# Bias of the final experts as a one-row product in the bank

### Which function is being tuned?

```python
exp_in  = jnp.einsum('tec,th->ech', dispatch, xt)              # 8 experts x 512 slots x 256
exp_out = jnp.einsum('ech,efh->ecf', exp_in, W) + b[:, None, :]
out     = jnp.einsum('tec,ecf->tf', combine, exp_out)          # combine holds the gate
x       = x + jnp.tanh(g_ffn[1]) * out
```

### What was edited?

The bias is loaded as one row on one partition instead of on all 128. Each chunk gets a third product into the same bank, ahead of the two others: a row of ones (1 row, 128 columns) against the bias row (1 row, 256 columns). VectorE no longer writes the sum of product and bias to a buffer of its own (`yb`, which goes); one operation reads the bank, multiplies by the gate and adds the row. TensorE's wait for a free bank goes by that operation.

```diff
     def weights(sp, e):
         sp.dma_start(w[e][:], T["W1"][e].rearrange("(h p) n -> p h n", p=P)).then_inc(done, 16)
-        sp.dma_start(bias[e][:], T["b1"][e].partition_broadcast(P)).then_inc(done, 16)
+        sp.dma_start(bias[e][0:1, :], T["b1"][e:e + 1]).then_inc(done, 16)
...
         def result(e, c):
-            nc.vector.scalar_tensor_tensor(y[e % 4][:, c, :], yb[e % 2][:, c, :], rows[e][:, c, D + 2:D + 3],
+            dve.wait_ge(y_ps, e * ST + c + 1 if e == 0 else e * ST + c // 2 * 2 + 2)
+            nc.vector.scalar_tensor_tensor(y[e % 4][:, c, :], place(e, c), rows[e][:, c, D + 2:D + 3],
                                            rows[e][:, c, 0:D], ALU.mult, ALU.add).then_inc(y_s, 1)
-        def chunk(e, c):
-            dve.wait_ge(y_ps, e * ST + c + 1)
-            nc.vector.tensor_tensor(yb[e % 2][:, c, :], place(e, c), bias[e][:], ALU.add).then_inc(yb_s, 1)
-            dve.wait_ge(yb_s, e * ST + c + 1)
-            result(e, c)
-
-        def pair(e, j):
-            dve.wait_ge(y_ps, e * ST + 2 * j + 2)
-            nc.vector.tensor_tensor(yb[e % 2][:, 2 * j:2 * j + 2, :], ps[4 + e % 2 * 2 + j][:].rearrange("p (c d) -> p c d", c=2),
-                                    bias[e][:].unsqueeze(1).broadcast_to([P, 2, D]), ALU.add).then_inc(yb_s, 2)
-            dve.wait_ge(yb_s, e * ST + 2 * j + 2)
-            for c in (2 * j, 2 * j + 1):
-                result(e, c)
...
         for e in range(1, EXPERTS):
-            pair(e, 0)
-            pair(e, 1)
+            for c in range(ST):
+                result(e, c)
...
         def product(e, c):
+            nc.tensor.matmul(place(e, c), ones[0:1, :], bias[e][0:1, :], start=True, stop=False)
             for h in range(HALVES):
                 ins = nc.tensor.matmul(place(e, c), rT[e % 2][:, h, c * P:(c + 1) * P],
-                                       w[e][:, h, :], start=(h == 0), stop=(h == HALVES - 1))
+                                       w[e][:, h, :], start=False, stop=(h == HALVES - 1))
             ins.then_inc(y_ps, 1)
...
             if e >= 2:
-                pe.wait_ge(yb_s, (e - 2) * ST + 2 * j + 2)
+                pe.wait_ge(y_s, (e - 2) * ST + 2 * j + 2)
             if e == 1:
-                pe.wait_ge(yb_s, 2 * j + 2)
+                pe.wait_ge(y_s, 2 * j + 2)
```

More of the change, by code:

```diff
@@ L2296, in first_choice_stage @@
     bias = S["b_1"] + [sb(f"g_b{i}", [P, D]) for i in range(4, EXPERTS)]
-    yb = two("g_yb", [P, ST, D])
+    ones = S["ones"]
     y, idx = [sb(f"g_y{i}", [P, ST, D]) for i in range(4)], [sb(f"g_idx{i}", [P, ST], I32) for i in range(4)]
@@ L2305, in first_choice_stage @@
     turned = lambda e, j: ST + 2 * (e - 1) + j + 1
-    xn_s, t_ps, rT_s, y_ps, yb_s, y_s, idx_s = (sem("pg_" + n) for n in ("xn", "t_ps", "rT", "y_ps", "yb", "y", "idx"))
+    xn_s, t_ps, rT_s, y_ps, y_s, idx_s = (sem("pg_" + n) for n in ("xn", "t_ps", "rT", "y_ps", "y", "idx"))
     slots_t = T["slots"].rearrange("(c p) d -> p c d", p=P)
@@ L2420, in on_vector @@
         index(0, 2, ST)
-        chunk(0, 0)
+        result(0, 0)
         norm(1, 0)
@@ L2424, in on_vector @@
         for c in range(1, ST):
-            chunk(0, c)
+            result(0, c)
         index(1, 0, ST)
         for e in range(1, EXPERTS):
-            pair(e, 0)
-            pair(e, 1)
+            for c in range(ST):
+                result(e, c)
             if e + 1 < EXPERTS:
```

### Where does the old version spend its time?

How to read it: one execution, slowest core, us unless ns; L and a number is a source line. 1 busy time by engine, 2 the same in 40 slices (tenths; PEclk the granted TensorE clock), 3 DMA queues, 4 the chain that set the end, 5 groups by cost and what they waited for, 6 DMA issues and landing times.

```text
span 738.2 us, 15120 instructions
## 1 busy us (share of the span) xinstructions
PE 667.1 (90%) x5465; PEld 476.3 (65%) x5465; DVE 421.4 (57%) x1302; ACT 329.0 (45%) x703; POOL 260.8 (35%) x377
## 2 busy tenths in 40 slices
PE   6999998999999985859999999999899999993991
PEld 4566664666666664647666665657778888882781
DVE  6553746688888856782122222111668887774572
ACT  2334342788888872544112122220645555520560
POOL 4101101344444422015554445233201333354375
PEclk9999999899999997999999999999999999997896
DMA  8659971577777129933372894324513473121842
GB/s 266 220 172 225 269 193 59 89 147 149 147 150 147 62 88 217 112 124 81 59 159 42 232 291 93 66 28 74 184 58 115 144 250 124 59 87 68 297 158 81
DMA packets 105074, 103.14 MB, mean 140 GB/s; under 512 B 22135, under 2 KB 95354, under 8 KB 104997
## 3 DMA queue, kind: packets, MB, share of 16 engines
q1 hardware_dynamic: 95784, 85.72, 44.9%
q0 software_dynamic: 9216, 16.46, 10.2%
HBM read 60.15 MB, written 42.25 MB: 139 GB/s over the span
## 4 chain that ended last, share of the span: by engine, by line
PE 48%; DVE 5%; issue 3%; DMA 2%; POOL 2%; ACT 1%; POOLq 0%; SPq 0%; DVEq 0%; ACTq 0%
PE pc L1574 10%; PE pc L1551 8%; PE pc L2442 4%; PE pc L960 3%; PE pc L2137 3%; PE pc L2130 3%; PE pc L2175 2%; PE pc L2128 2%; PE pc L1527 2%; PE pc L1570 1%; PE pc L2097 1%; PE pc L2197 1%; PE pc L1539 1%; PE pc L1554 1%; DVE d_stats L1863 1%
## 5 line engine op out<-in xcount | busy, mean ns | idle before, releaser
L624 ACT ACTIVATE probs<-pb,b_key_cols 128x512 f32<-128x512 f32 x128 | 91.8, 765 | 6.9 <-PE pb L794 6.7
L490 DVE TENSOR_REDUCE neg_max<-pb 128x4 f32<-128x512 f32 x128 | 81.2, 675 | 4.4 <-PE pb L774 3.7
L1397 POOL DMA_INDIRECT scratch_resid<-y,k_idx x32 | 54.7, 1709 | 82.0 <-DVE y L1459 81.4
L1574 PE MATMUL pc<-w_dn,mid 128*128 128x256 f32 x320 | 73.3, 384 | 0.0
L1502 ACT ACTIVATE mid<-pc,b_up 128x512 f32<-128x512 f32 x35 | 24.0, 687 | 109.7 <-PE pc L1551 109.7
L1574 PEld LDWEIGHTS pc<-w_dn,mid 128*128 128x128 f32 x320 | 59.5, 190 | 12.7 <-issue 5.3
L1551 PE MATMUL pc<-gT,w_up 128*128 128x512 f32 x140 | 61.2, 592 | 0.0
L1459 DVE TENSOR_SCALAR y<-pc,gate 128x256 f32<-128x256 f32 x32 | 15.5, 483 | 65.3 <-PE pc L1574 47.1
L1388 POOL DMA_INDIRECT rows<-scratch_rows,k_idx x32 | 31.3, 978 | 56.4 <-DVE k_idx L1255 44.0
L1551 PEld LDWEIGHTS pc<-gT,w_up 128*128 128x128 f32 x140 | 26.6, 190 | 30.5 <-issue 30.1
L807 PE MATMUL pb<-probs,v_wide 128*32 128x128 f32 x1024 | 42.5, 283 | 0.3
(11 more groups left out here) (360 smaller groups left out, 1463.8 us busy)
## 6 DMA issues: line engine op xcount, KB each, us to landing
qs<-scratch_qparts SPq DMA_DIRECT2D x48, 128.0 KB, 4.4
ks<-scratch_kparts SPq DMA_DIRECT2D x48, 128.0 KB
w_dn<-in_W_down SPq DMA_DIRECT2D x8, 640.0 KB
scratch_slots<-s_zero SPq DMA_DIRECT2D x1, 4160.0 KB, 19.4
c_in<-in_ctx SPq DMA_DIRECT2D x8, 512.0 KB, 6.3
s_x<-in_x SPq DMA_DIRECT2D x8, 512.0 KB, 7.0
scratch_ctxT<-cT SPq DMA_DIRECT2D x8, 512.0 KB, 6.3
scratch_resid<-s_x SPq DMA_DIRECT2D x16, 256.0 KB, 4.2
```

What stands on the lines that cost most here:

```text
L490: V.tensor_reduce(neg_max[:, h:h + 4], ps_s[b][:].rearrange("p (h k) -> p h k", h=4), AX.X, ALU.max, negate=True).then_inc(max_s, 1)
L624: A.activation(probs[2 * u + b][:], ps_st[b][:].rearrange("p (h q) -> p h q", h=4), ACT.Exp, bias=key_cols[:, 1, t:t + 1], scale=key_cols[ ...
L1397: pool.indirect_dma_start(out=T["resid"], out_offset=bass.IndirectOffsetOnAxis(ap=S["idx"][:, e, c:c + 1], axis=0), in_=y[e % 2][:, c, :], ...
L1574: ins = nc.tensor.matmul(here(c), mid[e % 2][m][:, c * P:(c + 1) * P], w_dn[e % 2][:, m, :], start=False, stop=(m == MT - 2))
```

### How long did it take before?

| what | value |
|---|---|
| median time | 739.03 us |
| time of the profiled execution | 739.95 us |
| span in its profile | 738.2 us |
| TensorE (PE) busy over the span | 667.1 us, 90% |
| VectorE (DVE) busy | 421.4 us, 57% |
| GpSimd (POOL) busy | 260.8 us, 35% |
| last stage: TensorE busy, 690 to 720 us | 30.0 of 30 us, granted clock 1.00 |
| last stage: VectorE busy, 690 to 720 us | 22.4 of 30 us |
| last stage: GpSimd busy, 690 to 720 us | 21.2 of 30 us |
| scatters of the output (L2344) | 32, mean 983 ns |

### What was predicted before the run?

The prediction took GpSimd's scatters to bound the kernel before and TensorE after. 13.9 us of added products move the last scatter from 732.35 to 739.69, 7.3 us more on 739.0: 746.4 us, between 743.5 and 748.5.

### What happened to the run time?

Slower: a run takes 3.1% more time than it did.

The changed kernel takes 764.7 us (median of ten runs, 759.53 to 788.34) against 739.9 us before (ten runs). The ratio is 1.0313, with a 95% interval of 1.0285 to 1.0340: 23.2 us slower, where 7.4 us slower was forecast. The ratio counts the seven executions from 759.53 to 765.98 us; three more, at 785.63 to 788.34 us and with a lower mean clock (0.933 to 0.937, against 0.962 to 0.973), stand outside it.

What follows compares the result with a forecast made beforehand.

Steps and rivals of the forecast that it cites:

- GpSimd bounds the stage before, TensorE after: Final experts: GpSimd's scatters take 5.16 us an expert, TensorE 4.34; with the change TensorE takes 6.07 and becomes the limit.
- The operation taken from VectorE gives nothing: VectorE's sum in the bank, final experts: only the last 0.70 + 0.03 us could count; VectorE is not the limit.
- The loads cut from 128 KB to 1 KB: Bias loads: they shrink, but no wait of TensorE in the final experts ends with them, so they were given nothing.
- The cost of the one-row product: TensorE, each chunk of the final experts: a one-row product costs as much as one over 128 rows, 0.434 us.
- the sum: TensorE in the final experts: 32 x 0.434 = 13.9 us of added products, so the last product ends at 736.96.
- How the added work reaches the end: Kernel end: after the later last product, the last scatter starts at 739.69 instead of 732.35, 7.3 us more.
- the last row of the chain: End of TensorE's chain of waits before the change: claimed to hold the last eight matmul records, ending at 723.09 us.

Runs made afterwards that it cites:

- second profile: The changed kernel run once more with nothing edited, for another trace: 765.72 us, ratio 1.0329; the profiled execution took 765.86 us.

### Why was the prediction wrong?

The forecast was 746.4 us, 743.5 to 748.5. The kernel became slower, in the way foretold, by three times as much: 23.2 us instead of 7.4 (764.7 us against 739.9, ratio 1.0313). The main cause: an fp32 product over one row between products over 128 rows costs 0.82 us of TensorE, not 0.43, because the weight loads on both sides of it are not done ahead; with the same 32 products over 128 rows the kernel took 747.4 us.

- **GpSimd bounds the stage before, TensorE after: right.** Before, GpSimd's scatters, one per 1.28 us, set the end, with TensorE 6.6 us ahead (what it lost at the last product less what the end lost, 32.4 - 25.8 us). An expert took TensorE 4.34 us and GpSimd 5.16. With the change it takes TensorE 2 x 3.81 = 7.6 us, and GpSimd waits for it at every pair.
- **The operation taken from VectorE gives nothing: right.** With the bias product left out and all else changed, the kernel took 738.95 us, ratio 0.9983 (0.9966 to 1.0000), though VectorE's busy time fell from 421.4 to 410.5 us. The loads cut from 128 KB to 1 KB are in that number too.
- **The cost of the one-row product: this step failed.** The prediction took it "to cost as much as one over 128, since as many columns pass: 0.434 us". That is true of the product itself: a one-row product right behind another one-row product took 0.44 us. It is not true of the place where it stands. Each visit from 128 rows to one and back adds 0.39 us: weight loads of the new row count start only after a gap of 0.17 to 0.33 us and together with their product, where loads of the same row count start some 0.2 us ahead of it, while the product before still runs. Three kernels give the same size: 1.69 against 1.29 us a chunk in the traces; 0.39 us less for a pair of chunks with one visit instead of two; 11.3 us between 28 one-row products and none (758.7 against 747.4 us). For 32 visits that is 12.5 us. The trace of the kernel before had the same 0.33 us gaps around its products over 43 rows, and 0.17 us more for the products behind them; the prediction drew nothing from it.
- **What the gap may be.** At each change of rows the weight loads stood still for 0.17 to 0.33 us. The Trainium skill, "TensorEngine Tiling (Array Packing)", section Key Properties, says that changing the tiling mode drains TensorE. The traces agree as far as they go: that the one-row product goes to the array in a mode of fewer rows is my inference, as the trace shows the gap and not the mode. Among its like a one-row product took 0.44 us, and one over 128 rows 0.43. The Trainium skill, "TensorE: Matmul & The Clock Gate", section "Why this matters for your kernels", has a single product over 32 rows take as long as one over 128. The traces agree, for one row in place of 32.
- **The clock was missing from the sum.** The sum took the full clock for all added work. TensorE enters the stage at 1.2 GHz after 8.5 us of idleness. The clock rose 5 us after its start before and 15 us after it in the changed kernel's second profile (in the first, of an execution of 785 us, only 62 us after it). There the last product ends 755.50 - 723.09 = 32.4 us later: 13.9 us of products, 12.5 of visits, 1.6 from a later start of the stage, and 4.4 left, about half of the 10 us more at half the clock. With expert 0's products alone over 128 rows the clock rose 5.4 us after the start, and all four times lay at 758.3 to 759.9 us. With expert 0's alone over one row two of four times were 4 and 8 us above the other two, at a lower mean clock. Over all executions the kernels without one-row products in expert 0 lie at most 5 us apart (the kernel before, 736.99 to 741.87 us), those with them 8 to 30 us. So one-row products there can delay the rise, but need not. In two profiles of such kernels the clock rose within 0.7 us of the start of the first one-row product; in the two of the changed kernel it had not, and stayed low for 11 and 59 us more. What decides it in a given execution stays open. The Trainium skill, "TensorE: Matmul & The Clock Gate", Part 1, says that activity releases the throttle, and that the moment varies by about half a microsecond from run to run. The 15 and 62 us of the changed kernel lie far outside that, and here the measurement decides.
- **How the added work reaches the end: right.** TensorE's 13.9 us were to make 7.3 of the end, as its lead over the scatters goes first. (723.09 and 13.9 make 736.98, not the 736.96 written, and the last row of the chain holds sixteen records, not eight; nothing hangs on either.) With all products over 128 rows the kernel became 1.0103 times as long, 7.6 us. The trace adds up likewise: of the 32.4 us at the last product, the last scatter moved 25.8 (732.35 to 758.14).

Together: 7.6 us of plain products, 12.5 of visits and about 3 of the clock in the middle of the runs make the 23.2 us measured. The share of the clock is what is left, not measured apart.

### What carries over to other kernels?

Cost a small product by its neighbours, not by its columns: one with few rows among products over 128 rows adds the exposed weight loads on both sides, here 0.39 us over its own 0.43 at the full clock. Where such a product is wanted, put those of few rows next to each other, or fill the operand to 128 rows (identity against a broadcast bias), and keep them out of the first microseconds after a gap of TensorE. And ask first whose time is spent: VectorE had time to spare here, and TensorE was only 6.6 us from setting the end. Look also through the whole trace for a place where such products stand already: here the earlier stage showed the gap.

### What did the runs show of the hardware?

- At the full clock one visit to a one-row fp32 product costs 0.39 us more than a product over 128 rows; the two products behind it take 1.06 us instead of 0.87. At the low clock (first profile of the changed kernel) the chunk takes 1.15 + 2.00 = 3.15 us.
- The gap in the weight loads is not special to one row: the kernel before has it, 0.33 us on each side, around products over 43 rows.
- After an idle gap of 8.4 to 9.0 us, the clock of TensorE rose 4 to 6 us after its start in six of the eight profiles, 15 us after it in the second profile of the changed kernel, and in the first only at 745 us, 62 us after it, with TensorE busy for 62.5 of 62.5 us. I had not expected that a TensorE without idle time can stay at 1.2 GHz for so long.
- Once up, the clock stayed at 1.00 through 50 us of the same stream (expert 0 over 128 rows, the others over one).
